# A state-space stage unrolled in Python: a convolution over a whole sequence read from PSUM, the D skip from transposed x, and the y gate on GpSimd

### What does this kernel compute?

```python
def _expert(x, in_w, conv_w, conv_b, dt_bias, A_log, D_skip, norm_w, out_w):
    zxbcdt = x @ in_w
    z = zxbcdt[..., :D_INNER]
    xBC = zxbcdt[..., D_INNER:D_INNER + CONV_DIM]
    dt = jax.nn.softplus(zxbcdt[..., -NHEADS:] + dt_bias)
    xp = jnp.pad(xBC, ((0, 0), (D_CONV - 1, 0), (0, 0)))
    xBC = sum((xp[:, k:k + T, :] * conv_w[:, k] for k in range(D_CONV))) + conv_b
    xBC = jax.nn.silu(xBC)
    xs = xBC[..., :D_INNER].reshape(B, T, NHEADS, HEADDIM)
    Bm = xBC[..., D_INNER:D_INNER + D_STATE]
    Cm = xBC[..., D_INNER + D_STATE:]
    A = -jnp.exp(A_log)
    y = _ssd(xs * dt[..., None], dt * A, Bm, Cm)
    y = y + D_skip[None, None, :, None] * xs
    y = y.reshape(B, T, D_INNER)
    y = y * jax.nn.silu(z)
    y = y * jax.lax.rsqrt(jnp.mean(y * y, -1, keepdims=True) + 1e-05) * norm_w
    return y @ out_w
routing = jax.nn.softmax(x @ router_w, axis=-1)
outs = jax.vmap(_expert, ...)(x, in_w, ...)
return jnp.einsum('ebtd,bte->btd', outs, routing)
```

### Which lines change?

`mamba_units` takes the place of `mamba_groups`. The loop is unrolled in Python, expert by expert within a sequence. A piece is now 128 channels over the 1024 tokens of a sequence, in two PSUM banks; it starts every second unit, 11 units before the one at hand, and the taps read PSUM directly, so that the copy to SBUF, the seam and the kept tails go. Silu is tanh on ScalarE, plus one on VectorE, one multiply on GpSimd. The D skip is a matmul of x as it lies before the transposition (channels by tokens) with a diagonal of 128 channels, two for each unit in place of four of 64 columns. The multiply by the gate z moves from VectorE to GpSimd. The norm's three small GpSimd steps are done once for four units. The term q of the exponent is no longer added by a matmul (pickQ) but is the bias of the exponential, one activation for each head. The unit's closing (transposition, square, output) comes six steps after its mixing, in place of one. In the diff the lines taken out of `mamba_groups` are left out, as they stand above.

```diff
-            for src, first in ((acs, 0), (q, 3)):
-                for part in range(3):
-                    out = parts[:, :, (first + part) * MEH:(first + part + 1) * MEH]
-                    do(V.tensor_copy(out, by_head(src)))
-                    if part < 2:
-                        do(V.tensor_tensor(by_head(src), by_head(src), out, ALU.subtract))
+            for part in range(3):
+                out = parts[:, :, part * MEH:(part + 1) * MEH]
+                do(V.tensor_copy(out, by_head(acs)))
+                if part < 2:
+                    do(V.tensor_tensor(by_head(acs), by_head(acs), out, ALU.subtract))
...
-            for n in range(MEH):
+            for n in range(ME * 2):
                 do(V.tensor_scalar(m.diagD[:, n, :], k.ident[:, :], m.dsk[:, n:n + 1], None, ALU.mult))
...
+def mamba_units(k, m, S):
     nc = k.nc
+    NJ = SEQ // P
+    NP = BATCH * ME
+    NU, NB = NP * NJ, CW // P
+    NQ = NU // GRP
+    OPEN, ZLEAD, CLOSE = 1, 4, 6
+    PIECE = 11
+    cv, th = S("cv", [P, 2, SEQ]), S("th", [P, SEQ])
+    xbc, sz = S("xbc", [P, 2, NB, SEQ]), S("sz", [P, 8, ZW])
     state, carried = S("state", [P, ME, ZW]), S("carried", [P, 2, ZW])
     XB, L, M, Xw = S("XB", [P, 2, ZW + P]), S("L", [P, 2, MH * P]), S("M", [P, 2, MH * P]), S("Xw", [P, 2, ZW])
...
+    piece = k.ps[:, 0:2, :].rearrange("p b n -> p (b n)")
+    bankZ, bankX, bankL, bankY, bankS, bankYT = (k.ps[:, i, :] for i in range(2, 8))
+    bankCB, bankO = bankX[:, 3 * P:4 * P], bankYT[:, ZW:ZW + D]
     heads = lambda t: t.rearrange("p (h d) -> p h d", h=MH)
     def inc(ins, sig):
         ins.then_inc(sig.sem, 1)
     def wait(eng, sig, n):
+        if n > 0:
+            eng.wait_ge(sig.sem, sig.at(n))
+    def unit(u):
+        pas, j = divmod(u, NJ)
+        seq, e = divmod(pas, ME)
+        return pas, e, j, seq * NJ + j
+    def piece_of(t, lag):
+        first = t - lag + PIECE
+        n = first // 2
+        return n if first % 2 == 0 and 0 <= n < NP * NB else None
+    steps = range(-PIECE, NU + CLOSE + 2)
+    ok = lambda u: 0 <= u < NU
     k.start()
     with nc.Block() as block:
         @block.tensor
         def _(pe):
+            def project(n):
+                pas, blk = divmod(n, NB)
+                seq, e = divmod(pas, ME)
+                wait(pe, a["conv"], n)
+                for half in range(2):
+                    ins = nc.tensor.matmul(piece[:, half * 512:(half + 1) * 512],
+                                           m.win[:, e, ZW + blk * P:ZW + (blk + 1) * P],
+                                           k.xnT[:, seq * SEQ + half * 512:seq * SEQ + (half + 1) * 512],
+                                           start=True, stop=True)
+                inc(ins, a["proj"])
+            def z_unit(u):
+                _, e, _, tile = unit(u)
+                wait(pe, b["z_gate"], u)
+                inc(nc.tensor.matmul(bankZ[:, 0:ZW], k.xnT[:, tile * P:(tile + 1) * P], m.win[:, e, 0:ZW],
+                                     start=True, stop=True), b["z"])
+            def open_unit(u):
+                pas, e, j, tile = unit(u)
                 cols = slice(j * P, (j + 1) * P)
                 if j == 0:
+                    wait(pe, a["silu"], pas * NB + 4)
+                wait(pe, b["XB"], u)
+                wait(pe, b["M"], u)
+                inc(nc.tensor.matmul(bankCB, xbc[:, pas % 2, 2, cols], xbc[:, pas % 2, 3, cols], start=True, stop=True),
+                    b["cb"])
                 for blk in range(3):
+                    ins = nc.tensor.transpose(bankX[:, blk * P:(blk + 1) * P], xbc[:, pas % 2, blk, cols], k.ident[:, :])
                 inc(ins, b["x_turned"])
+                wait(pe, b["L"], u)
+                rows = m.rows[:, tile * P:(tile + 1) * P]
                 nc.tensor.matmul(bankL, m.identb[:, :], m.future[:, :, :].rearrange("p h l -> p (h l)"),
                                  start=True, stop=False, skip_group_check=True)
                 for h in range(MH):
                     ins = nc.tensor.matmul(bankL[:, h * P:(h + 1) * P], m.pickA[:, e * MH + h, :], rows,
                                            start=False, stop=(h == MH - 1), skip_group_check=True)
                 inc(ins, b["exponent"])
+            def mix_unit(u):
+                pas, e, j, _ = unit(u)
+                r, cols = u % 2, slice(j * P, (j + 1) * P)
+                wait(pe, b["XB"], u + 1)
+                wait(pe, b["Xw"], u + 1)
+                wait(pe, b["state"], u)
                 inc(nc.tensor.matmul(bankS[:, 0:ZW], XB[:, r, ZW:ZW + P], Xw[:, r, :], start=True, stop=True), b["s"])
+                wait(pe, b["t2"], u)
+                nc.tensor.matmul(bankY[:, ZW:2 * ZW], xbc[:, pas % 2, 3, cols], state[:, e, :], start=True, stop=True)
                 for h in range(MH):
+                    hd = slice(h * HD, (h + 1) * HD)
+                    if h % 2 == 0:
+                        blk = h // 2
+                        nc.tensor.matmul(bankY[:, blk * P:(blk + 1) * P], xbc[:, pas % 2, blk, cols],
+                                         m.diagD[:, e * 2 + blk, :], start=True, stop=False, skip_group_check=True)
+                    if h == 0:
+                        wait(pe, b["M"], u + 1)
+                    ins = nc.tensor.matmul(bankY[:, hd], M[:, r, h * P:(h + 1) * P], XB[:, r, hd], start=False, stop=True,
+                                           skip_group_check=True)
+                inc(ins, b["y"])
+            def turn_unit(u):
+                wait(pe, b["y2"], u + 1)
+                wait(pe, b["added"], u)
                 for blk in range(2):
+                    ins = nc.tensor.transpose(bankYT[:, blk * P:(blk + 1) * P], y2[:, u % 8, blk * P:(blk + 1) * P],
+                                              k.ident[:, :])
                 inc(ins, b["yT_turned"])
+            def out_unit(u):
+                _, e, _, _ = unit(u)
+                wait(pe, b["yT"], u + 1)
                 for blk in range(2):
+                    ins = nc.tensor.matmul(bankO, yT[:, u % 2, blk * P:(blk + 1) * P],
+                                           m.wout[:, e, blk, :], start=(blk == 0), stop=(blk == 1))
                 inc(ins, b["out"])
             wait(pe, init, 1)
+            for t in steps:
+                if ok(t + ZLEAD):
+                    z_unit(t + ZLEAD)
+                if ok(t + OPEN):
+                    open_unit(t + OPEN)
+                if ok(t - CLOSE):
+                    turn_unit(t - CLOSE)
+                if ok(t):
+                    mix_unit(t)
+                if ok(t - CLOSE):
+                    out_unit(t - CLOSE)
+                if piece_of(t, 0) is not None:
+                    project(piece_of(t, 0))
         @block.scalar
         def _(act):
             A = nc.scalar
+            def begin(n):
+                e, blk = n // NB % ME, n % NB
+                c = e * NB + blk
                 wait(act, a["proj"], n + 1)
+                wait(act, a["silu"], n - 1)
+                inc(A.activation(cv[:, n % 2, :], piece[:, :], ACT.Identity, scale=m.cw[:, c, TAPS - 1:TAPS],
+                                 bias=m.cb[:, c:c + 1]), a["started"])
+            def tanh_piece(n):
                 wait(act, a["conv"], n + 1)
+                wait(act, a["silu"], n)
+                inc(A.activation(th[:, :], cv[:, n % 2, :], ACT.Tanh), a["tanh"])
+            def z_unit(u):
+                wait(act, b["z"], u + 1)
+                wait(act, b["y2"], u - 7)
+                inc(A.activation(sz[:, u % 8, :], bankZ[:, 0:ZW], ACT.Tanh, scale=0.5), b["z_tanh"])
+            def open_unit(u):
+                _, e, _, tile = unit(u)
+                r = u % 2
+                wait(act, b["x_turned"], u + 1)
+                wait(act, b["y"], u - 1)
                 inc(A.copy(XB[:, r, :], bankX[:, 0:ZW + P]), b["XB"])
+                wait(act, b["exponent"], u + 1)
+                wait(act, b["M"], u - 1)
+                for h in range(MH):
+                    c = tile * MEH + e * MH + h
+                    ins = A.activation(L[:, r, h * P:(h + 1) * P], bankL[:, h * P:(h + 1) * P], ACT.Exp,
+                                       bias=m.q[:, c:c + 1])
+                inc(ins, b["L"])
+            def square(u):
+                wait(act, b["y2"], u + 1)
+                wait(act, b["squared"], u)
+                wait(act, gain_ready, u // GRP - 1)
+                inc(A.activation(sq[:, :], y2[:, u % 8, :], ACT.Square, scale=0.5 * float(ZW) ** -0.5,
+                                 accum_out=ss[:, u // GRP % 2, u % GRP:u % GRP + 1]), b["squared"])
+            def close_unit(u):
+                wait(act, b["yT_turned"], u + 1)
+                wait(act, b["out"], u - 1)
+                inc(A.copy(yT[:, u % 2, :], bankYT[:, 0:ZW]), b["yT"])
             A.activation(k.spare[:, 1:2], k.zero[:, 0:1], ACT.Exp)
+            for t in steps:
+                if piece_of(t, 1) is not None:
+                    begin(piece_of(t, 1))
```

(185 more changed lines are left out.)

178 lines of the change are left out of this document (8 added, 170 removed).

### Where does the old version spend its time?

One profiled execution on the slowest core, in us unless ns is written; L12 is line 12 of the kernel. 1 busy time (PEld: TensorE's weight loads), 2 busy tenths in 40 slices (PEclk: granted clock), 3 DMA queues, 4 the chain that ended last, 5 costly groups with the idle time before them and its releaser, 6 DMA issues. The chain is left out here.

```text
span 2335.5 us, 43515 instructions
## 1 busy us (share of the span) xinstructions
PE 1826.8 (78%) x11694; PEld 1473.8 (63%) x11695; DVE 1591.6 (68%) x3963; ACT 913.9 (39%) x2055; POOL 1230.1 (53%) x1498
## 2 busy tenths in 40 slices
PE   3989745999999989899986789933988389827893
PEld 3559732777777777777776459932877156626773
DVE  4445477999999999999985544467454634585455
ACT  1323214655555555555552222211554133204551
POOL 2017442888787878787883007611777100105773
PEclk9999855999999999999997899955999567758997
DMA  6001120000000000000004001150111200211114
GB/s 194 1 11 47 52 53 1 1 2 0 0 0 1 0 1 0 0 0 1 0 1 158 1 1 47 41 154 11 51 49 49 74 1 0 80 38 37 50 50 132
DMA packets 59915, 81.02 MB, mean 35 GB/s; under 512 B 23808, under 2 KB 29984, under 8 KB 59808
## 3 DMA queue, kind: packets, MB, share of 16 engines
q1 hardware_dynamic: 45728, 51.01, 6.9%
q0 software_dynamic: 14080, 28.86, 4.2%
HBM read 54.94 MB, written 24.90 MB: 34 GB/s over the span
## 5 line engine op out<-in xcount | busy, mean ns | idle before, releaser
L650 POOL DMA_INDIRECT rows_in<-xn_rows,slot_token x220 | 234.1, 1064 | 462.9 <-SPq L643 397.1
L1386 DVE SCALAR_TENSOR_TENSOR cv<-xb,cw,cv 128x512 f32<-128x512 f32 x384 | 321.9, 838 | 14.8
L656 POOL DMA_INDIRECT y_rows<-y,slot_row x220 | 217.3, 988 | 97.6 <-DVE y L781 45.2
L684 PE MATMUL ps<-gT,w_slot 128*128 128x128 f32 x1760 | 249.2, 286 | 0.9 <-ACT gT L718 0.8
L696 PE MATMUL ps<-w,inner_slot 128*128 x1760 | 237.3, 278 | 6.6 <-DVE y L787 4.3
L684 PEld LDWEIGHTS ps<-gT,w_slot 128*128 128x128 f32 x1760 | 220.5, 197 | 16.2 <-issue 4.6
L696 PEld LDWEIGHTS ps<-w,inner_slot 128*128 128x128 f32 x1760 | 213.7, 192 | 14.8 <-issue 13.1
L764 DVE TENSOR_TENSOR hb<-ps,b 128x512 f32<-128x512 f32 x142 | 98.2, 692 | 159.4 <-PE ps L684 158.9
L1298 PE MATMUL ps<-XB,diagD 128*128 128x64 f32 x1024 | 198.1, 275 | 0.0
L1485 POOL TENSOR_TENSOR th<-th,cv 128x512 f32<-128x512 f32 x128 | 165.0, 1289 | 50.2 <-ACT th L1349 50.2
L1297 PE MATMUL ps<-XB,M 128*128 128x64 f32 x1024 | 191.1, 268 | 0.0
(11 more groups left out here) (253 smaller groups left out, 4434.4 us busy)
## 6 DMA issues: line engine op xcount, KB each, us to landing
w<-in_L_ffn_W SPq DMA_DIRECT2D x6, 2048.0 KB, 11.2
back<-y_rows SPq DMA_DIRECT2D x48, 256.0 KB, 5.5
xn_rows<-xn SPq DMA_DIRECT2D x32, 256.0 KB, 3.7
rows_in<-xn_rows,slot_token POOLq DMA_INDIRECT x220, 2.6
y_rows<-y,slot_row POOLq DMA_INDIRECT x220, 2.3
out_x<-x SPq DMA_DIRECT2D x8, 256.0 KB, 3.3
win<-in_L_attn_in_w SPq DMA_DIRECT2D x1, 1544.0 KB, 10.3
b<-in_L_ffn_b SPq DMA_DIRECT2D x2, 512.0 KB, 11.4
```

What stands on the lines that cost most here:

```text
L650: nc.gpsimd.indirect_dma_start(k.rows_in[:, q, :], None, k.xn_rows[:, :], bass.IndirectOffsetOnAxis(ap=k.slot_token[:, s:s + 1], axis=0)). ...
L656: nc.gpsimd.indirect_dma_start(kept, bass.IndirectOffsetOnAxis(ap=k.slot_row[:, s:s + 1], axis=0), k.y[:, s % RING, :], None).then_inc(sto ...
L684: ins = nc.tensor.matmul(h1[:, u, b * P:(b + 1) * P], w[:, b * P:(b + 1) * P], k.gT[:, r, :], start=True, stop=True)
L1386: tap = lambda i: V.scalar_tensor_tensor(cv[:, blk, :], xb[:, r, i:i + GT], m.cw[:, c, i:i + 1], cv[:, blk, :], ALU.mult, ALU.add)
```

### How long did it take before?

| | |
|---|---|
| time, median of 3 | 2350.6 us |
| the profiled execution: its time, its span | 2337.25 us, 2335.5 us |
| busy in that span: PE / PEld / DVE / ACT / POOL | 78% / 63% / 68% / 39% / 53% |
| first and last start of the y2 multiply (VectorE) | 414.1 us, 1249.6 us |
| mean granted TensorE clock | 0.875 of full speed |

### What happened to the run time?

Slower: a run takes 0.83% more time than it did.

The changed kernel takes 2364.03 us, the median of 10 runs (2360.9 to 2372.33); the kernel before takes 2344.11 us in its 10 runs beside them (2338.81 to 2352.19). The ratio is 1.0083, with a 95% interval of 1.0065 to 1.0101: slower by 0.8%, where 105 us less was forecast.

What follows compares the result with a forecast made beforehand. The prediction took TensorE, about 5.5 us a unit, as the bound and expected 5.8 with waits. 114 us less for 128 units, 8 less scalar part, 17 more fill and drain: 105 less, 2245 us, range 2200 to 2290.

Steps and rivals of the forecast that it cites:

- VectorE falls to about 4.5 us a unit: Mamba stage: VectorE, 6.33 us a unit before, loses y gate, seam write and tails copy, has cheaper taps, gains the plus one.
- TensorE falls to about 5.5 us a unit: Mamba stage: TensorE, 6.15 us a unit before, loses half its D matmuls (about 0.45) and pickQ (about 0.2).
- That it becomes the bound: Mamba stage: TensorE, at about 5.5 us a unit, was to become the bound.
- 5.8 us a unit: Mamba stage: expected time of a unit with waits, in place of 6.69; over 128 units, 114 us less.
- The GpSimd chain of gate, silu, carry and state: Every second unit: gate 0.8, silu 2.65, carry 0.75, state and two sums 1.1, with latencies about 5.6 us.
- The strongest way to the other side: GpSimd and VectorE delay each other, GpSimd's chain binds at 7 us every unit: 40 us and more slower, near 2395; slower 0.06.
- Scalar part shorter by 8 us: Scalar part: guessed to take 8 us off the kernel.
- Fill and drain 17 us longer: Start and end of the stage: eleven steps ahead with pieces of double size, seven behind, adding about 17 us.
- 6.69 us a unit before: Middle of the Mamba stage, kernel before: 29.9 units in 200 us, counted from VectorE's 359 instructions, 12 a unit.

### Why was the prediction wrong?

The forecast was 105 us less: 128 units at 5.8 us in place of 6.69 (114 less), 8 less in the scalar part, 17 more in fill and drain. The kernel is 20 us slower. The change made every engine's work per unit smaller, and the unit did not get shorter: 6.62 us from one state matmul to the next, against 6.58 before. The units are 119 us of the error, fill and drain 12.

The main cause is the new order of the work and the moment at which the pieces start. Two words for what follows: a pass is the eight units of one expert in one sequence, with four pieces; a pair is two units, in which one piece is worked on. TensorE waits 4.39 us at the start of each pass, for the silu of the pass's last piece, and 1.84 us in each of the pass's three other pairs, for an addition to x. These waits give back all that the lighter engines had gained, and a longer fill and drain make the whole slower. With the pieces started two units earlier, the addition to x moved ahead of the second tap and all else of the change in place, the kernel took 2223.65 us, 140 less than the changed kernel's 2364.03 and 5.3% less than the kernel before (ratio 0.947, 0.9433 to 0.9508).

- *VectorE falls to about 4.5 us a unit: right.* In a pair of units it is busy 8.99 of 12.33 us, 4.5 each. The taps, 1.275 us over 1024 columns, were put at 1.25; the plus one, 0.34 a unit, at 0.3 to 0.6.
- *TensorE falls to about 5.5 us a unit: right, a little less in fact.* It is busy 10.49 of the 12.33 us, 5.2 each. *That it becomes the bound: wrong* for this kernel, where it is busy 80% of the time and idle in two regular places. It comes near with both waits mended: there it is busy 94%, and still waits 0.65 us in each pair.
- *5.8 us a unit: the step that failed.* It was TensorE's busy time with an allowance for waits. The trace shows 6.17 us in the steady pairs (12.33 us each) and 5.3 us more at each edge between two passes, 6.82 in all. Two terms make the difference.
  - The edge of a pass. The last of its four pieces is ready 4.39 us too late. Pieces start 11 units ahead, so that GpSimd makes this piece's silu at the end of one step, behind the gate, and TensorE needs it at the start of the next. TensorE then runs for some us at half its clock (1.2 GHz). The prediction had no edge in it. With the pieces started 13 units ahead the kernel took 2289.05 us, 75 less, with the granted clock at 1.00 in place of 0.93.
  - The chain within a pair: projection, ScalarE's start of the convolution, the exponential, M, first tap, state and sums, second tap, addition to x, transposition of the next y into the same PSUM bank. It is 12.33 us long, and the addition stands behind the second tap, 1.19 us, although what it adds has long been there. With only the addition moved ahead of the tap the kernel took 2313.77 us, 50 less, and the pair 11.15 us.
- *The GpSimd chain of gate, silu, carry and state, 5.6 us on every second unit: a wrong place.* In the steady pairs nothing waits for it: the carry ends at 1019.76 and the state, whose last wait is for TensorE, starts at 1020.36. Where silu's length and place do count is the edge: with the gate's multiply back on VectorE the wait there fell from 4.39 to 0.22 us, while each pair lost 0.81 and some pairs ran in part at half clock. A pass stayed at 54.6 us in the mean, and the kernel took 2359.88 us in one run.
- *The strongest way to the other side* (GpSimd's and VectorE's instructions delay each other, and GpSimd's chain takes 7 us in every unit) had the right sign by a mechanism that did not happen. VectorE's taps kept to 1.27 us and its plus one to 0.69. Only GpSimd's gate was at times longer, 1.11 us beside the plus one against 0.72, where nothing waited for it.
- *Scalar part shorter by 8 us, a guess: 7.5*, and the units start 8.6 sooner. It came out near by luck. About 5 us of it are three VectorE instructions that took 2.20, 2.12 and 2.38 us while GpSimd was still writing the constants pickA and pickQ, and take 0.43, 0.43 and 0.69 now that pickQ is gone and GpSimd is done before them; the prediction did not name them.
- *Fill and drain 17 us longer: 29.3*, of which the drain is 13.1, since a unit now closes six steps after its mixing. This was under-sized by 12 us.
- *6.69 us a unit before: right* for the middle of the stage, where it is 6.68 by the state matmuls. The mean of 6.58 is lower because of the last units, beside which no pieces run; they are shorter after the change too. The error does not come from here.

The error lies in reading a bound from the busy times. The same sum of work in another order, with the pieces two units earlier, ran 140 us faster.

### What carries over to other kernels?

When a kernel with in-order engines is rewritten, sum the work of each engine only to find the floor; then write down one period and follow each buffer that is used again, here the PSUM bank that the addition must free, through every engine's order back to itself. Keep long instructions (1.2 us taps, a 2.4 us silu) behind the short ones that free a buffer or end a wait. Look apart at the edge where a new pass needs its last piece, and count the lead from the step in which the last engine on the way is done: here a piece starts 11 units ahead, and its silu left no full step before the first use.

### What did the runs show of the hardware?

- A TensorE wait of 4.39 us, once in 54.6 us, was followed each time by half clock (0.50 to 0.53 behind all 15 such waits, one of them 3.57 us): a unit's matmuls from the first one, CB, to the first M took 4.64 us in place of 2.30. With the pieces two units earlier, waits of 1.84 us in every pair and none longer, the clock stayed at 1.00. With the gate's multiply back on VectorE the waits were 1.81 and 2.64 us, and behind 17 of 44 TensorE was slower: behind the 2.64 us wait that ended at 1017.98 the granted clock was 0.50, behind the one that ended at 1045.88 it was 1.00. So the length of the last wait alone did not decide it. In the changed kernel part of the half-clock time was free, since the first pair of the pass has no 1.84 us wait: it took 13.06 us (1001.62 to 1014.68) against 12.33.
- VectorE's multiply of two SBUF operands, 128x256, took 0.98 us in the median before (0.90 in the mean, 0.42 at least, 1.42 at most) with GpSimd 81% busy, and 0.43 in the median (0.78 at most) with GpSimd 41% busy, in the kernel with the gate back on VectorE. The taps over 512 columns had lasted 0.75 to 1.83 us with both operands in SBUF; over 1024 columns with one in PSUM all of those between 600 and 1200 us are near 1.27. The Trainium skill, "SBUF — State Buffer", section "SBUF: two separate sides", says that VectorE and GpSimd share a port pair, which a VectorE instruction with two SBUF inputs and a GpSimd instruction that reads SBUF take by turns, whole instructions at a time; the 0.98 against 0.43 agrees with it.
- The bias of the exponential costs an activation per head: four over 128 columns took 1.14 to 1.16 us, one over 512 columns 0.62 before. It spares TensorE a matmul and lengthens the closed chain of a pair by half a us; what it is worth alone was not tried.
